# Column inverse of a 2D Haar transform: split float32r products replaced by half-width float32 products

## What was changed

The column inverse is computed in float32 from one contiguous copy of a unit's coefficients (ScalarE); the low part and its GpSimd subtraction are gone. Each block of 128 coefficients is multiplied by a half of the columns, 128. What a block owes to the other half is carried by row 0 of each block: sums and differences of row 0 of the two blocks are formed beforehand, in four groups a batch, which the sync engine brings from one partition to several, VectorE combines, and the sync engine returns; the first two rows of each half are combined by VectorE in place. The layout of the coefficients changes, so that the weights of the column transform are contiguous, and the copy of the spectrum is in two instructions, the first reversed.

```diff
+def edge_schedule():
+    load_at, turn_at = {}, {}
+    for b in range(BATCH):
+        end = last_forward_step(b)
+        for n, last_item in enumerate((end - 12, end + 3, end + 21, end + 36)):
+            load_at[last_item + 2] = (b, n)
+            turn_at[last_item + 2 if n % 2 else last_item + 3] = (b, n)
+    return load_at, turn_at
...
-        coef = sb("coef", [P, 2, NBLK, 2 * ITEMS, CH, 2])
+        coef = sb("coef", [P, 2, NBLK, 2 * ITEMS, 2, CH])
...
-        fwd = sb("fwd", [P, NBLK, SIDE])
-        inv = sb("inv", [P, NBLK, SIDE], f32r)
+        fwd = sb("fwd", [P, NBLK, EDGE])
+        inv_half = sb("inv_half", [P, NBLK, P])
...
-        signs = sb("signs", [P, 3, 1024], bf16)
-        turned = sb("turned", [P, 2, 2, 2, NBLK, P], f32r)
+        signs = sb("signs", [P, 2, 1024], bf16)
+        turned = sb("turned", [P, 2, 2, NBLK, P])
...
-        pair_sum = sb("pair_sum", [P, NBLK, CH])
+        edge = sb("edge", [P, 4, 2 * CH])
+        pair_sum = edge[:, 0, :].rearrange("p (b c) -> p b c", b=NBLK)
+        edge_sum = edge[0:1, :, :].rearrange("p (h a) n -> p h (a n)", h=2)
...
+            def edge_rows(n, block):
+                h, part = divmod(n, 2)
+                a = 2 + part * 2 * (ITEMS // 2)
+                e = 2 * ITEMS if part else a + 2 * (ITEMS // 2)
+                return coef[0:1, h, block, a:e, :, :].rearrange("p g a c -> p g (a c)"), e - a
+            def load_edge(b, n):
+                h, part = divmod(n, 2)
+                sp.wait_ge(thresholded, b * 2 * ITEMS + (h * (ITEMS + 1) + (ITEMS // 2, ITEMS - 1)[part]))
+                after(sp, edge_back, 32 * (4 * b + n))
+                if n == 1:
+                    sp.wait_ge(coarse_ready, b + 1)
+                if n == 2:
+                    sp.wait_ge(split_ready, b + 1)
+                for block in range(NBLK):
+                    src, rows_n = edge_rows(n, block)
+                    sp.dma_start(edge[0:rows_n, block, :], src).then_inc(edge_loaded, 16)
+            def return_edge(b, n):
+                sp.wait_ge(edge_ready, 4 * b + n + 1)
+                for block in range(NBLK):
+                    dst, rows_n = edge_rows(n, block)
+                    sp.dma_start(dst, edge[0:rows_n, 2 + block, :]).then_inc(edge_back, 16)
...
-                    four = [coef[:, h, m, 2 * q:2 * q + 2, :, g].rearrange("p g c -> p (g c)") for m in range(NBLK)]
-                    mm(ps[:, spec_bank(k), o:o + EDGE], four[0], fwd[:, 0, 0:EDGE], start=True, stop=False, skip_group_check=True)
-                    last = mm(ps[:, spec_bank(k), o + SIDE - EDGE:o + SIDE], four[1], fwd[:, 1, SIDE - EDGE:SIDE],
+                    two_rows = [coef[:, h, m, 2 * q + g, :, :].rearrange("p a c -> p (a c)") for m in range(NBLK)]
+                    mm(ps[:, spec_bank(k), o:o + EDGE], two_rows[0], fwd[:, 0, :], start=True, stop=False, skip_group_check=True)
+                    last = mm(ps[:, spec_bank(k), o + SIDE - EDGE:o + SIDE], two_rows[1], fwd[:, 1, :],
                               start=False, stop=True, skip_group_check=True)
...
                 for c in range(2):
-                    for part in range(2):
-                        for m in range(NBLK):
-                            last = mm(ps[:, cols_bank(v), c * SIDE:(c + 1) * SIDE], turned[:, v % 2, part, c, m, :], inv[:, m, :],
-                                      start=(part, m) == (0, 0), stop=(part, m) == (1, NBLK - 1))
+                    for m in range(NBLK):
+                        last = mm(ps[:, cols_bank(v), (c * NBLK + m) * P:(c * NBLK + m + 1) * P],
+                                  turned[:, v % 2, c, m, :], inv_half[:, m, :], start=True, stop=True)
...
-                nc.scalar.copy(coef[:, h, :, :, 2 * cp:2 * cp + 2, :].rearrange("p b g c r -> p c (b g) r"),
-                               ps[:, B_COEF, :].rearrange("p (c n r) -> p c n r", c=2, r=2)).then_inc(coef_ready, 1)
+                nc.scalar.copy(coef[:, h, :, :, :, 2 * cp:2 * cp + 2].rearrange("p b g a c -> p (b g a) c"),
+                               ps[:, B_COEF, :].rearrange("p (c n) -> p n c", c=2)).then_inc(coef_ready, 1)
             def take_spec(k):
                 act.wait_ge(spec_psum, k + 1)
                 after(act, mix_psum, k - 1)
-                nc.scalar.copy(spec[:, k % 2, :, :].rearrange("p r q -> p (r q)"), ps[:, spec_bank(k), :]).then_inc(spec_ready, 1)
+                src = ps[:, spec_bank(k), :].rearrange("p (r q) -> p r q", r=2)
+                nc.scalar.copy(spec[:, k % 2, :, 0:P], src[:, :, P - 1::-1])
+                nc.scalar.copy(spec[:, k % 2, :, P:SIDE], src[:, :, P:SIDE]).then_inc(spec_ready, 1)
             def sign_and_size(k):
                 act.wait_ge(scaled, k + 1)
-                after(act, soft_ready, k - 2)
-                nc.scalar.activation(signs[:, k % 3, :], mixed[:, k % 3, :], ACT.Sign)
+                after(act, soft_ready, k - 1)
+                nc.scalar.activation(signs[:, k % 2, :], mixed[:, k % 3, :], ACT.Sign)
                 nc.scalar.activation(mixed[:, k % 3, :], mixed[:, k % 3, :], ACT.Abs).then_inc(size_ready, 1)
-            def turn_high(v):
+            def turn(v):
                 b, h, cp = unit_place(v)
                 if h == 0:
                     act.wait_ge(split_ready, b + 1)
                 else:
                     act.wait_ge(thresholded, (b + 1) * 2 * ITEMS)
+                act.wait_ge(edge_back, 32 * (4 * b + 2 * h + 2))
                 after(act, cols_psum, v - 1)
-                nc.scalar.copy(turned[:, v % 2, 0, :, :, :].rearrange("p c b (g r) -> p c (b g) r", r=2),
-                               coef[:, h, :, :, 2 * cp:2 * cp + 2, :].rearrange("p b g c r -> p c (b g) r")).then_inc(turned_high, 1)
+                nc.scalar.copy(turned[:, v % 2, :, :, :].rearrange("p c b n -> p (b n) c"),
+                               coef[:, h, :, :, :, 2 * cp:2 * cp + 2].rearrange("p b g a c -> p (b g a) c")).then_inc(turned_ready, 1)
...
+            def combine_edge(b, n):
+                rows_n = 2 * (ITEMS // 2 - n % 2)
+                dve.wait_ge(edge_loaded, 32 * (4 * b + n + 1))
+                V.tensor_tensor(edge[0:rows_n, 2, :], edge[0:rows_n, 0, :], edge[0:rows_n, 1, :], ALU.add)
+                V.tensor_tensor(edge[0:rows_n, 3, :], edge[0:rows_n, 0, :], edge[0:rows_n, 1, :], ALU.subtract
+                                ).then_inc(edge_ready, 1)
+            side = [coef[0:1, :, m, 0:2, :, :].rearrange("p h g a c -> p h (g a c)") for m in range(NBLK)]
+            def couple_sides(b):
+                dve.wait_ge(side_step, 3 * b + 1)
+                V.tensor_tensor(edge_sum[:, :, :], side[0], side[1], ALU.add).then_inc(side_step, 1)
+                V.tensor_tensor(side[1], side[0], side[1], ALU.subtract).then_inc(side_step, 1)
+                dve.wait_ge(side_step, 3 * b + 3)
+                V.tensor_copy(side[0], edge_sum[:, :, :]).then_inc(split_ready, 1)
...
                     if step == last_forward_step(b) + 7:
-                        couple(b, lambda: dve.wait_ge(thresholded, b * 2 * ITEMS + ITEMS + 1), split_step, split_ready)
+                        dve.wait_ge(edge_back, 32 * (4 * b + 2))
+                        couple(b, lambda: dve.wait_ge(thresholded, b * 2 * ITEMS + ITEMS + 1), split_step, side_step)
+                        couple_sides(b)
...
                     if step == last_forward_step(b) + 2:
+                        dve.wait_ge(edge_back, 32 * (4 * b + 1))
...
+                if step in edge_turn_at:
+                    combine_edge(*edge_turn_at[step])
...
-                G.tensor_tensor(coef[:, h, :, 2 * q:2 * q + 2, :, :].rearrange("p b g c r -> p r b (g c)"), v[:, 0], v[:, 1],
+                G.tensor_tensor(coef[:, h, :, 2 * q:2 * q + 2, :, :].rearrange("p b g a c -> p g b (a c)"), v[:, 0], v[:, 1],
                                 ALU.add).then_inc(thresholded, 1)
-            def turn_low(v):
-                b, h, cp = unit_place(v)
-                pool.wait_ge(turned_high, v + 1)
-                G.tensor_tensor(turned[:, v % 2, 1, :, :, :].rearrange("p c b (g r) -> p c (b g) r", r=2),
-                                coef[:, h, :, :, 2 * cp:2 * cp + 2, :].rearrange("p b g c r -> p c (b g) r"),
-                                turned[:, v % 2, 0, :, :, :].bitcast(f32).rearrange("p c b (g r) -> p c (b g) r", r=2),
-                                ALU.subtract).then_inc(turned_ready, 1)
...
-                if step + 1 in inv_at:
-                    turn_low(inv_at[step + 1])
...
+    def half_sides(m):
+        second = np.concatenate([np.ones((1, P), np.float32), m[P + 1:, P:]])
+        return np.ascontiguousarray(np.stack([m[:P, :P], second], 1))
+    by_partition = np.concatenate([np.arange(P - 1, -1, -1), np.arange(P, SIDE)])
```

More of the change, by code:

```diff
@@ L105, in conv_wavelet_kernel @@
     img_nth, img_free_after = img_loads()
+    edge_load_at, edge_turn_at = edge_schedule()
+    edge_back_at = edge_turn_at
     ctx = ExitStack()
@@ L146, in conv_wavelet_kernel @@
```

(35 more changed lines are left out.)

## The program it belongs to

```python
y = irfft2(rfft2(x, s) * rfft2(k, s), s)[..., :256, :256] + x * bias   # layer 0
f1 = haar2d(y)                        # Haar transform of rows and columns
for i in range(2):
    f4 = einsum('bchw,oc->bohw', f1 * v[i], conv_w[i])
    acc = acc + sign(f4) * relu(abs(f4) - tau[i])
out = haar2d(acc, inverse=True) + y
```

## Baseline

| | |
|---|---|
| measured time | 1995.99 us median of 3 (1995.82 to 1999.41) |
| profiled execution | 1994.5 us, span 1992.6 us |
| TensorE (PE) busy | 1882.3 us, 94% |
| VectorE (DVE) busy | 1234.4 us, 62% |
| GpSimd (POOL) busy | 1212.0 us, 61% |
| ScalarE (ACT) busy | 1204.8 us, 60% |
| bytes from and to memory | 287.93 MB read, 134.48 MB written |
| the column inverse: L365 TensorE, L429 ScalarE, L568 GpSimd | 308.3, 165.7, 400.5 us busy |

### Profiler output for the unedited kernel

How to read it: one execution, slowest core, us unless ns; L and a number is a source line. 1 busy time by engine, 2 the same in 40 slices (tenths; PEclk the granted TensorE clock), 3 DMA queues, 4 the chain that set the end, 5 groups by cost and what they waited for, 6 DMA issues and landing times.

```text
span 1992.6 us, 41770 instructions
## 1 busy us (share of the span) xinstructions
PE 1882.3 (94%) x15888; PEld 1746.3 (88%) x15888; DVE 1234.4 (62%) x1586; ACT 1204.8 (60%) x1796; POOL 1212.0 (61%) x772
## 2 busy tenths in 40 slices
PE   5999998999999999999999999999999999977777
PEld 4999998999999999899999999899999999866655
DVE  3224556766656565866655555776665656778875
ACT  1335555766656666766655666666665656666654
POOL 0003555776645656866655656776664565699985
PEclk9999999999999999999999999999999999989989
DMA  6997775666797778576688887566678788422357
GB/s 197 280 272 225 212 212 155 185 212 214 219 282 234 250 234 239 156 217 217 214 272 243 244 238 247 159 212 214 221 233 272 238 246 236 150 80 96 103 171 235
DMA packets 288514, 425.18 MB, mean 213 GB/s; under 512 B 24896, under 2 KB 156352, under 8 KB 288320
## 3 DMA queue, kind: packets, MB, share of 16 engines
q1 hardware_dynamic: 288320, 422.51, 69.4%
HBM read 287.93 MB, written 134.48 MB: 212 GB/s over the span
## 4 chain that ended last, share of the span: by engine, by line
PE 83%; POOL 10%; DMA 3%; ACT 1%; DVE 1%; issue 1%; SPq 0%; ACTq 0%; DVEq 0%
PE ps L355 12%; PE ps L317 11%; PE ps L308 11%; PE ps L328 11%; PE ps L365 10%; PE ps L342 7%; PE ps L307 6%; PE ps L319 6%; PE ps L343 5%; PE ps L373 5%; POOL turned L568 4%; POOL mixed L555 4%; POOL coef L562 2%; DMA toep_y<-taps_dram 1%; DMA out<-done 1%
## 5 line engine op out<-in xcount | busy, mean ns | idle before, releaser
L555 POOL TENSOR_TENSOR mixed<-mixed,t_sb 128x1024 f32<-128x1024 f32 x256 | 496.4, 1939 | 332.2 <-ACT mixed L420 332.0
L568 POOL TENSOR_TENSOR turned<-coef,turned 128x512 fp32r<-128x512 f32 x256 | 400.5, 1565 | 435.8 <-ACT turned L429 435.8
L490 DVE SCALAR_TENSOR_TENSOR conv<-img,bias_sb,ps 128x256 f32<-128x256 f32 x512 | 223.4, 478 | 297.8 <-PE ps L319 288.0
L435 ACT CAST cols<-ps 128x512 fp32r<-128x512 f32 x256 | 150.2, 587 | 420.3 <-PE ps L365 419.7
L505 DVE SCALAR_TENSOR_TENSOR mixed<-mixed,signs 128x1024 f32<-128x1024 f32 x256 | 368.0, 1437 | 33.4 <-POOL mixed L555 33.1
L355 PE MATMUL ps<-mix,spec 64*128 64x128 f32 x4096 | 300.7, 286 | 54.4 <-DVE mixed L498 49.3
L308 PE MATMUL ps<-toep_x,img 128*128 128x128 f32 x2048 | 335.6, 276 | 8.5 <-DMA toep_x<-taps_dram 6.0
L355 PEld LDWEIGHTS ps<-mix,spec 64*128 64x128 f32 x4096 | 252.3, 189 | 89.4 <-issue 50.9
L562 POOL TENSOR_TENSOR coef<-mixed 128x512 f32<-128x512 f32 x256 | 328.6, 1284 | 1.3 <-DVE mixed L505 1.3
L517 DVE TENSOR_TENSOR done<-ps,done 128x512 f32<-128x512 f32 x256 | 176.1, 688 | 245.6 <-PE ps L373 240.2
L365 PE MATMUL ps<-inv,turned 128*128 128x256 f32 x2048 | 308.3, 293 | 15.1 <-POOL turned L568 14.9
(11 more groups left out here) (34 smaller groups left out, 2207.6 us busy)
## 6 DMA issues: line engine op xcount, KB each, us to landing
toep_y<-taps_dram SPq DMA_DIRECT2D x256, 256.0 KB, 4.6
conv_dram<-conv SPq DMA_DIRECT2D x256, 256.0 KB, 5.2
img<-in_x SPq DMA_DIRECT2D x128, 512.0 KB, 5.5
done<-conv_dram SPq DMA_DIRECT2D x256, 256.0 KB, 4.6
out<-done SPq DMA_DIRECT2D x256, 256.0 KB, 4.5
img<-in_x SPq DMA_DIRECT2D x128, 256.0 KB, 4.2
toep_x<-taps_dram SPq DMA_DIRECT2D x128, 256.0 KB, 3.9
toep_x<-taps_dram SPq DMA_DIRECT2D x128, 128.0 KB, 3.3
```

The costliest lines, as they stand in the source:

```text
L555: G.tensor_tensor(v, v, t_sb[:, h * ITEMS + q, :].unsqueeze(2).to_broadcast([P, 16, CH]), ALU.subtract).then_inc(diff_ready, 1)
L568: G.tensor_tensor(turned[:, v % 2, 1, :, :, :].rearrange("p c b (g r) -> p c (b g) r", r=2), coef[:, h, :, :, 2 * cp:2 * cp + 2, :].rearra ...
```

## Forecast, written ahead of the run

TensorE was taken to bound the long middle and GpSimd the end; gains of 12 + 6 + 30 + 10 us less 20 us for round trips gave 38 us, so 1958 us, range 1915 to 1992 us.

## Timing with the edit

Change in run time: -0.22%.

The kernel after takes 1991.78 us, median of 20 runs (1990.14 to 1994.78), against 1996.8 us before. The ratio is 0.9978, with a 95% interval of 0.9971 to 0.9984: faster by 0.2%, where 38 us, 1.9%, had been forecast.

The account below looks back on a forecast made before the run.

Parts of the forecast that it names:

- TensorE's steps: Long TensorE-bound middle: cheaper column-inverse products save 12 us over some 200 units, contiguous column-transform weights perhaps 6 us.
- The last batch's steps with items: End without forward work: deleting GpSimd's subtraction cuts a step from 5.31 to about 4.3 us, saving about 30 us.
- The round trips and the couplings: Row 0's four trips a batch through the sync queue, plus six small VectorE operations per boundary: cost 5 us a batch, 20 us.
- The strongest way to be slower: Sixteen round trips each expose about 6 us on blocked engines: 96 us against 58 gained, 2034 us; slower by over 0.2%: 0.08.
- The units after the last item: Steps after the last item, at the kernel's end: perhaps 10 us saved, while transfers limit them.

## Review

### Why the prediction was right about the products and the GpSimd work, and wrong about the sum

The main cause of the small result, 1991.8 us after 1996.8: the change saves about 45 us in the steady steps and in the last batch, and three quarters of that are lost again in the round trips of row 0. With all four trips of a batch left out the kernel took 1958.1 us, 33.7 us less; with the fourth alone left out it took 1963.3 us, so the fourth costs 28.4 of them. The last units of the kernel give more back, because they run into a wait for stores: with the load of the residual issued two steps later the kernel took 1974.2 us, 17.6 us less. That 1991.8 us still lies inside the range that was stated, 1915 to 1992 us, is luck: gains and losses of over 40 us each nearly cancel.

Below, a unit is one of the 64 inverse units of a batch, counted from 0. Units 0 to 24 and 32 to 56 of the first three batches are the steady steps.

- **TensorE's steps, said to save 12 us by the products and 6 us by contiguous weights: right.** The eight products of the column inverse fell from 0.95 to 0.89 us, as forecast from the row transform, and the column transform by about 0.04 us a step. Together 24 units take 158.75 us where they took 161.31, 0.107 us a unit; the six steady stretches, 144 units, save 15.4 us, where 18 were forecast over some 200. The Trainium skill, FP8 and Floating Point Precision, TensorE Precision Notes, says that true float32 makes four passes through the array. By an estimate from that, four products of 128 columns and eight float32r ones of 256, if those make one pass each, stream the same 2,048 columns, which agrees with 0.89 against 0.95 us: half the columns was never half the time.

- **The last batch's steps with items, said to fall from 5.31 to 4.3 us and to save 30 us: right, with one term missed.** From unit 8 to unit 24 of the last batch a step took 4.28 us (1817.88 to 1886.31 us, 16 steps), and VectorE became the engine without idle time, 100 of 100 us. From unit 0 to unit 28 of that batch, read at VectorE's addition of the residual, the kernel went from 19.83 us behind the kernel before to 9.66 us ahead, a gain of 29.5 us. The operations listed for VectorE add up to 4.86 us, so 4.3 hung on the guess that the longest, of 2.29 us, would shrink; it took 1.89 us on average in these steps. ScalarE's copy of the coefficients was kept at 0.65 us and took 1.13; ScalarE rose from 70 to 93 of 100 us busy. That error cost nothing that showed, as VectorE set the step.

- **The round trips and the couplings, charged at 5 us a batch, 20 us in all: the step that failed; they cost more than twice that.** By the starts of the same instructions in both timelines they cost 43 us: 22.5 us between units 24 and 32 of the first three batches, 14.6 us at the four starts of an inverse, and 5.9 us in the last batch. Of the starts only a part is the trips': from unit 56 to the next batch the kernel after takes 77.4 us in the first two batches, without trips 75.8 and before 74.3. The prediction named the waits of VectorE, ScalarE and the sync engine, but charged a batch with no more than the 4 to 5 us of one transfer. The fourth trip alone cost 7 us a batch. It is asked for in the step in which VectorE waits for it, behind that step's large transfers: in the first batch the load was issued 2.07 us after VectorE had arrived, the trip held VectorE for 8.44 us and ScalarE for 10.66 us, and TensorE stood for 5.24 us. At a granted clock of 0.53 its next two groups of eight products, of 1.06 us each in the timeline just before, then took 2.05 us and 1.92 us, overlapped in part; until the clock was back this cost 2.5 us. The prediction had no term for that clock. The Trainium skill, TensorE: Matmul & The Clock Gate, Part 1, has an idle array fall to 1.2 GHz; the trace agrees with its 0.53.

- **What holds the load is its place, not the wait for a store.** The chain of waits first suggested that the sync engine stood at a residual load until a store had landed. With that load two steps later the sync engine did not stand there, and units 24 to 32 still took 53.4 to 54.0 us, as in the kernel after (53.7 to 54.1) and not as without the fourth trip (45.8 to 46.1). With the fourth load one step earlier, and the trips ahead of the residual load in a step, VectorE waited only 2.10 us for the load, but ScalarE then 6.76 us for the return; units 24 to 32 took 50.4 to 51.3 us, the kernel 1981.5 us.

- **The strongest way to be slower, all sixteen trips exposed at 6 us each: about right in size for four of them, wrong for twelve.** Without the fourth trip of each batch the other twelve cost 5.2 us together. What they cost shows between unit 56 and the next batch, where the second trip lies, which is loaded and used in one step: 1.6 us in each of the first two batches. The first and the third, which have a step between load and use, show no loss in the first three batches: the steady stretches in which they lie take 158.7 and 180.6 us with and without them.

- **The units after the last item, said to save 10 us while transfers limit them: the direction missed.** After unit 28 of the last batch the kernel lost 9.2 us (from 9.66 to 0.47 ahead): 5.9 us to the fourth trip, then 4.4 us gained while units took 1.51 us each, then 7.7 us lost at 2.41 us each. The rate of the memory was not the limit: with the residual load placed two steps later transfers of the same sizes ran at 339 GB/s instead of 221 and these units took 1.53 us, with TensorE alone in the chain of waits of most of them. It was the order of the sync engine, in which each residual load waits for a store of the step before, 4.3 us. Before, the chain over GpSimd's subtraction, 1.91 us a unit, hid most of that; there the same edit brings 6.0 us.

In sum, by the two profiled executions: 58 us of gains were forecast, 10 of them in the last units. 45 us came, and the last units lost 3 us beside the trip. 20 us were charged and 43 came. (These executions lie 0.4 us apart, the medians 5.0 us.) The forecast read the gains of TensorE and of the last batch's steps rightly, missed the longer ScalarE copy, and took the waits for small.

### What to carry to other kernels

A small transfer costs what stands behind it in the program order of the engines that wait for it. Before adding one, ask how many steps lie between its issue and its first waiter, and again between its return and the next. Removing work from one engine is worth the distance to the next limit and no more: look up the next limit of every stage, the last units too. See whether a ring of buffers is really as deep as its count says, or only as deep as the order of waits lets it be.

### What the runs showed of the hardware beside that

- A transfer of 15 KB took 2.3 us from issue to landing when the queues had drained, and 4.6 to 5.5 us behind transfers of 256 and 512 KB. The Trainium skill, DMA: Bandwidth & Descriptors, Rules for kernel authors, says that under 64 KB one pays mostly overhead, and that a DMA should be issued early and its semaphore waited for late. The trace agrees: the stores of 256 KB, 17 times the bytes, took 4.5 us. With such transfers in front the small one took twice as long.
- The ScalarE copy of 128x512 float32 grew from 0.65 to 1.12 us on average when neighbouring elements were written 1 KB apart instead of side by side and kept in float32; the runs don't separate the two. It cost no time that showed: the steady steps became shorter by what TensorE saved.
- Two kernels that move the same bytes ran at 221 and 339 GB/s in their last units; only the place of one load in the sync engine's order differed.
